# The eight-bit feed-forward of a four-layer block: scaling its weights and normalising its input on GpSimd during the attention before it, and one block with single sequences

### What is the reference?

```python
x = x + _L0_xattn_ref(_layernorm(x), ctx, ctx, ...)
x = x + _L0_ffn_ref(_layernorm(x), clip_x, clip_down, w_gate, w_up, w_down)
x = x + _L1_xattn_ref(...)   # and so on to layer 3
```

```python
def _act_fake_quant(x, clip_factor):
    scale = sigmoid(clip_factor) * max(abs(x)) / 127
    return clip(round(x / scale), -128, 127) * scale
def _weight_fake_quant(w):
    scale = max(abs(w), axis=1, keepdims=True) / 127
    return clip(round(w / scale), -128, 127) * scale
xq = _act_fake_quant(x, clip_x[0])
h = silu(xq @ _weight_fake_quant(w_gate).T) * (xq @ _weight_fake_quant(w_up).T)      # 704 wide
y = _act_fake_quant(h, clip_down[0]) @ _weight_fake_quant(w_down).T
```

### Which lines change?

Four things are done.

The 14 weight chunks are scaled on POOL instead of ACT, inside L0a: ten of them in the steps 13 to 15, the other four after POOL's last step. Their factors are made by DVE in two lots, in step 12 and at the end of step 15.

For sequences 0 to 13, DVE aggregates the statistics two steps after the sequence's own step, and POOL makes the reciprocal standard deviation (by a power of -0.5) and a normalised copy (`EarlyMax.take_in`), so that DVE can take the largest magnitudes of pairs of sequences at the end of L0a (`EarlyMax.reduce`, seven of them). In L0f only sequences 14 and 15 are normalised before the global maximum; the others are normalised again by DVE, four in front of it and the rest between scaling and clipping of the quarters.

In L0f PE turns gate and up without a wait for the scaling and the down weights only after the global maximum; ACT loads the Silu table at the start. DVE's and POOL's steps in L0a are all written out singly.

The two blocks of L0f become one, and its second part runs over single sequences: in step b ACT scales sequence b+1 and copies b; DVE clips b+1, scales the result of b-1, takes the statistics of b-2 and adds b-1.

```diff
@@ attention(), POOL: one step, and the sweep
+                    if kind == PLAIN:
+                        done = st.at(-2)
+                        if 13 <= st.b < NB:
+                            beside[0].put_magic(pool, 0, 10 * (st.b - 13) // 3, 10 * (st.b - 12) // 3)
+                        if done and done.b < EarlyMax.COUNT:
+                            beside[2].take_in(pool, g, done.b)
-                sweep(pool, step)
+                if kind == PLAIN:
+                    for b in range(-2, NB + 2):
+                        step(FixedStep(b, NB))
+                    beside[0].put_magic(pool, 1, *FakeQuantWeights.LOTS[1])
+                else:
+                    sweep(pool, step)
@@ attention(), DVE: one step
                         mine(prev, 3)
+                        if kind == PLAIN and st.b == NB:
+                            beside[2].reduce(dve, 0, 4)
                         piece(cur, least, 1)
...
                         piece(cur, least, 3)
+                        if kind == PLAIN:
+                            done = st.at(-2)
+                            if st.b == 12:
+                                beside[0].factors(dve, 0)
+                            if done and done.b < EarlyMax.COUNT:
+                                beside[2].aggregate(dve, g, done.b)
...
                         mine(cur, 0)
                         piece(last, norm_out)
                         piece(nxt, add_q)
                         mine(cur, 1)
+                        if kind == PLAIN and st.b == NB:
+                            beside[2].reduce(dve, 4, 5)
                         piece(last, add_out)
+                        if kind == PLAIN and st.b == NB:
+                            beside[2].reduce(dve, 5, EarlyMax.LUMPS)
...
                         if cur and (not isinstance(cur.b, int) or cur.b >= 2):
                             beside[0].row_max(dve, g, cur.b - 2)
+                        if st.b == NB - 1:
+                            beside[0].factors(dve, 1)
@@ new class
+class EarlyMax:
+    COUNT, LINKS = 14, 4
+    LUMPS = COUNT // 2
+    def aggregate(self, dve, g, b):
+        dve.wait_ge(self.s_stats, b + 1)
+        dve.bn_aggr(g.kept_mv[:, b, :], g.stats[:, b, :]).then_inc(self.s_aggr, 1)
+    def take_in(self, pool, g, b):
...
+        pool.wait_ge(self.s_aggr, b + 1)
+        link(1, pool.tensor_scalar(base, g.kept_mv[:, b, 1:2], 1.0, LN_EPS, ALU.mult, ALU.add))
+        link(2, pool.tensor_scalar(minus, g.kept_mv[:, b, 0:1], -1.0, 0.0, ALU.mult, ALU.add))
+        link(3, pool.tensor_tensor(rstd, base, g.minus_half[:, :], ALU.pow))
+        link(4, pool.tensor_scalar(self.xt[:, b, :], g.x[:, b, :], minus, rstd, ALU.add, ALU.mult))
+    def reduce(self, dve, lo, hi):
+        for n in range(lo, hi):
+            dve.wait_ge(self.s, self.LINKS * 2 * (n + 1))
+            dve.tensor_reduce(self.top[:, n:n + 1], self.xt[:, 2 * n:2 * n + 2, :], AX.XY, ALU.max,
+                              apply_absolute_value=True)
@@ class FakeQuantWeights
+    LOTS = ((0, 10), (10, 2 * FC0 + DC))
...
+    def put_magic(self, pool, n, lo, hi):
+        pool.wait_ge(self.s_inv, n + 1)
+        for k in range(lo, hi):
+            pool.tensor_scalar(self.chunk(k), self.chunk(k), self.inv[:, k:k + 1], MAGIC, ALU.mult, ALU.add)
@@ fake_quant_ffn(), PE
-                    if k % 4 == 0:
-                        pe.wait_ge(s_w2, k // 4 + 1)
...
+                for k in range(GATE_UP):
+                    turn_w(k)
...
                 gm1.tensor(pe, g, half_col[:, 0:1], s_col, 1)
+                for k in range(GATE_UP, NL):
+                    turn_w(k)
@@ fake_quant_ffn(), ACT
-                ln.scalar_start(act)
-                act.wait_ge(q8.s_inv, 1)
-                put_magic(0, FC0)
-                put_magic(FC0, 2 * FC0)
-                put_magic(2 * FC0, 2 * FC0 + DC)
                 act.activation(act_scale[:, 0:1], w["clip_x"], ACT.Exp, scale=-1.0).then_inc(s_sc, 1)
                 act.activation(act_scale[:, 1:2], w["clip_down"], ACT.Exp, scale=-1.0).then_inc(s_sc, 1)
+                load_table(act, g, ACT.Silu)
@@ fake_quant_ffn(), DVE
+                dve.tensor_reduce(amax[:, 0:1], early.top, AX.X, ALU.max).then_inc(s_amax, 1)
...
+                dve.wait_ge(s_rstd, 1)
+                normalise(LATE, NB)
...
                 dve.tensor_reduce(half_col[:, 0:1], amax[:, :], AX.X, ALU.max).then_inc(s_col, 1)
+                normalise(0, TG)
...
                     dve.tensor_scalar(part, part, act_scale[:, 5:6], MAGIC, ALU.mult, ALU.add).then_inc(s_dr, 1)
+                    if q < NG - 1:
+                        normalise(TG * (q + 1), min(TG * (q + 2), LATE))
@@ fake_quant_ffn(), second part on ACT (PE and DVE alike)
-                sweep_pairs(act, step)
+                for b in range(-1, NB + 2):
+                    step(FixedStep(b, NB))
```

More of the change, by code:

```diff
@@ L341, in _ @@
                 dve.memset(g.nmagic[:, :], -MAGIC)
+                dve.memset(g.minus_half[:, :], -0.5)
                 dve.wait_ge(s_const, 6)
@@ L507, in attention @@
         SETS = 4 if pruned else 2
+        if kind == PLAIN:
+            beside[2].place(sec)
         if kind == MIXED:
@@ L887, in _ @@
                 sweep(act, step, ahead=first_step)
-                if kind != MIXED:
+                if kind not in (MIXED, PLAIN):
                     load_table(act, g, ACT.Sqrt)
@@ L1091, in _ @@
                     fill()
-                    sweep(dve, step, ahead=0, behind=2)
+                    if kind == PLAIN:
+                        for b in range(NB + 2):
+                            step(FixedStep(b, NB))
+                    else:
+                        sweep(dve, step, ahead=0, behind=2)
 QMAX = 127.0
@@ L1289, in _, with step @@
                 gm2.tensor(pe, g, half_col[:, 1:2], s_col, 2)
+                def step(st):
+                    cur = st.at(0)
+                    if not cur:
+                        return
+                    s, before = cur.s, cur.earlier(2)
+                    pe.wait_ge(s_hq[s], cur.v)
+                    if before:
+                        pe.wait_ge(s_yt[s], before.v)
+                    for f in range(FC0):
+                        mm = pe.matmul(banks[s][:, 0:D], hq[:, s, f, :], wdT[:, f, :], start=(f == 0),
+                                       stop=(f == FC0 - 1))
+                    mm.then_inc(s_y[s], 1)
+                for b in range(-1, NB + 2):
+                    step(FixedStep(b, NB))
             @block.scalar
@@ L1314, in _ @@
                     ps = banks[k % 6][:, 0:3 * P]
-                    take_off(k, dst, ps if k < 8 else ps.rearrange("p (m n) -> p m n", m=3))
-                load_table(act, g, ACT.Silu)
+                    take_off(k, dst, ps if k < GATE_UP else ps.rearrange("p (m n) -> p m n", m=3))
                 for i in range(NG):
@@ new lines, in _, with step @@
+                dve.tensor_tensor(act_scale[:, 6:7], top, act_scale[:, 3:4], ALU.mult).then_inc(s_down, 1)
+                dve.wait_ge(s_down, 1)
+                dve.reciprocal(act_scale[:, 7:8], act_scale[:, 6:7]).then_inc(s_down, 1)
+                dve.tensor_scalar(sd_row[:, :], sd_row[:, :], act_scale[:, 6:7], None, ALU.mult).then_inc(s_down, 1)
+                def step(st):
+                    nxt, old, done = st.at(1), st.at(-1), st.at(-2)
+                    if nxt:
+                        hb = h[:, :, bass.ts(nxt.b, P)]
+                        dve.wait_ge(s_hr[nxt.s], nxt.v)
+                        dve.tensor_scalar(hb, hb, MAGIC + QMAX, MAGIC - QMAX - 1.0, ALU.min, ALU.max
+                                          ).then_inc(s_hc[nxt.s], 1)
+                    if old:
+                        s = old.s
+                        if at_first(old):
+                            dve.wait_ge(s_down, 3)
+                        dve.wait_ge(s_y[s], old.v)
+                        dve.tensor_tensor(yt[:, s, :], banks[s][:, 0:D], sd_row[:, :], ALU.mult).then_inc(s_yt[s], 1)
+                    if done:
+                        dve.wait_ge(s_x[done.s], done.v)
+                        apart(dve, g)
+                        dve.bn_stats(g.stats[:, done.b, :], g.x[:, done.b, :])
+                    if old:
+                        dve.wait_ge(s_yt[s], old.v)
+                        dve.tensor_tensor(g.x[:, old.b, :], yt[:, s, :], g.x[:, old.b, :], ALU.add).then_inc(s_x[s], 1)
@@ L1454, in bitlinear_ffn, with at_first @@
+                def at_first(q):
+                    return isinstance(q.b, int) and q.b == 0
+                for b in range(-1, NB + 2):
+                    step(FixedStep(b, NB))
 def bitlinear_ffn(nc, g, w, q3):
@@ L2608, in program @@
         setup(nc, g, a, first)
-        attention(nc, g, "L0a", PLAIN, w0, None, ["L0_xattn"], later, (q8, q3))
-        fake_quant_ffn(nc, g, f0, q8, q3)
+        attention(nc, g, "L0a", PLAIN, w0, None, ["L0_xattn"], later, (q8, q3, early))
+        fake_quant_ffn(nc, g, f0, q8, q3, early)
```

185 lines of the change are left out of this document (90 added, 95 removed).

### What did one profiled run look like?

One profiled execution on the slowest core, in us unless ns is written; L12 is line 12 of the kernel. 1 busy time (PEld: TensorE's weight loads), 2 busy tenths in 40 slices (PEclk: granted clock), 3 DMA queues, 4 the chain that ended last, 5 costly groups with the idle time before them and its releaser, 6 DMA issues. The chain is left out here.

```text
span 1178.6 us, 28078 instructions
## 1 busy us (share of the span) xinstructions
PE 1010.9 (86%) x9206; PEld 827.6 (70%) x9206; DVE 893.8 (76%) x2532; ACT 751.8 (64%) x2800; POOL 246.1 (21%) x467
## 2 busy tenths in 40 slices
PE   3999976667999985677999998999999898889997
PEld 3788855245787762455777767999998786667775
DVE  4798977976888877996777773765665798689996
ACT  2787878495888876986777773221121454579996
POOL 2232310002222211433223220000000121423331
PEclk8899986958999998878999997999999899699999
DMA  7340000000000000002322000000000110000000
GB/s 238 96 153 14 18 1 1 1 0 19 15 14 13 14 2 1 1 0 90 83 86 76 13 6 1 1 0 0 0 0 1 33 33 10 1 15 14 13 14 19
DMA packets 44667, 32.66 MB, mean 28 GB/s; under 512 B 16424, under 2 KB 43696, under 8 KB 44592
## 3 DMA queue, kind: packets, MB, share of 16 engines
q1 hardware_dynamic: 44592, 31.72, 9.0%
HBM read 23.32 MB, written 2.10 MB: 22 GB/s over the span
## 5 line engine op out<-in xcount | busy, mean ns | idle before, releaser
L820 ACT ACTIVATE L1a_pr<-L1a_scores,L1a_nm 128x128 f32<-128x128 f32 x256 | 93.1, 417 | 4.5 <-DVE L1a_nm L897 3.7
L820 ACT ACTIVATE L2a_pr<-L2a_scores,L2a_nm 128x128 f32<-128x128 f32 x256 | 90.9, 393 | 5.4 <-DVE L2a_nm L897 5.4
L820 ACT ACTIVATE L0a_pr<-L0a_scores,L0a_nm 128x128 f32<-128x128 f32 x256 | 90.9, 392 | 2.3 <-DVE L0a_nm L897 2.3
L820 ACT ACTIVATION_READ_ACCUMULATOR L1a_pr<-L1a_scores,L1a_nm 128x1 f32 x256 | 65.4, 255 | 0.0
L897 DVE TENSOR_REDUCE L2a_nm<-L2a_scores 128x4 f32<-128x512 f32 x64 | 42.2, 682 | 24.6 <-PE L2a_scores L666 24.6
L1851 PE MATMUL L2f_inner<-L2f_taT,L2f_loraBT 128*128 128x128 f32 x512 | 59.7, 275 | 0.9 <-DVE L2f_hs L2003 0.9
L1923 ACT COPY L2f_xTb<-L2f_xT 128x256 f32<-128x256 f32 x16 | 6.3, 409 | 84.5 <-PE L2f_inner L1840 84.5
L1840 PEld LDWEIGHTS L2f_inner<-L2f_xTb,L2f_wiT 128*128 128x128 f32 x512 | 58.3, 192 | 1.5 <-ACT L2f_loraBT L1807 1.1
L1840 PE MATMUL L2f_inner<-L2f_xTb,L2f_wiT 128*128 128x128 f32 x512 | 58.6, 275 | 0.9 <-ACT L2f_loraBT L1807 0.9
L820 ACT ACTIVATION_READ_ACCUMULATOR L2a_pr<-L2a_scores,L2a_nm 128x1 f32 x256 | 59.3, 232 | 0.0
L1851 PEld LDWEIGHTS L2f_inner<-L2f_taT,L2f_loraBT 128*128 128x128 f32 x512 | 58.4, 192 | 1.1 <-issue 1.1
(11 more groups left out here) (611 smaller groups left out, 3161.5 us busy)
## 6 DMA issues: line engine op xcount, KB each, us to landing
setup_ctx_nat<-in_ctx SPq DMA_DIRECT2D x4, 512.0 KB, 5.6
x_all<-in_x SPq DMA_DIRECT2D x1, 2048.0 KB, 12.5
L0a_ctxT<-ctxT_all SPq DMA_DIRECT2D x16, 128.0 KB, 2.0
L_ffn_w_w<-in_L_ffn_w SPq DMA_DIRECT2D x2, 1024.0 KB, 7.3
L1a_ctxT<-ctxT_all SPq DMA_DIRECT2D x16, 128.0 KB, 2.0
L2a_ctxT<-ctxT_all SPq DMA_DIRECT2D x16, 128.0 KB, 2.0
L3a_mem<-in_ctx SPq DMA_DIRECT2D x16, 128.0 KB, 2.1
out<-x_all SPq DMA_DIRECT2D x16, 128.0 KB, 1.7
```

Of the source, the lines that this page charges most:

```text
L820: ex = act.activation(pr[q.s][:, j, h, :], S[j][:, h * P:h * P + P], ACT.Exp, bias=nm[q.s][:, j, h:h + 1], scale=-1.0, accum_out=ls[q.s][: ...
```

### How fast was the old version?

| | us |
|---|---|
| median of three runs | 1178.22 |
| lowest and highest | 1176.28, 1178.74 |
| span of the profiled execution, first to last instruction | 1178.6 |
| PE busy | 1010.9 (86%) |
| DVE busy | 893.8 (76%) |
| ACT busy | 751.8 (64%) |
| POOL busy | 246.1 (21%) |

### What was expected?

PE was taken to bound L0a, a serial chain L0f's head, ACT its second part. Terms -9.1 - 1.9 + 0.4 + 0.3 + 1.9 = -8.4 us gave 1169.8 us, range 1165.5 to 1175.0.

### Faster or slower?

Change in run time: -1.0%.

The changed kernel takes 1163.98 us (median of 1162.34 to 1165.62), the kernel before 1177.25: ratio 0.9897, 95% interval 0.9880 to 0.9914. Run twice more beside the kernel before it gave 0.9895 (0.9870 to 0.9919) and 0.9894 (0.9878 to 0.9909). Over all executions the mean is 1164.8 against 1177.0, so the change brings 12.2 us, not the 8.4 of the sum. 1163.98 lies outside the range 1165.5 to 1175.0, and so does the mean; of the two repeats one has its median inside (1165.64), the other not (1165.05). The direction was right, the size too small.

What follows compares the result with a forecast made beforehand.

Steps and rivals of the forecast that it cites:

- "h", the ramp: Rest of L0f's first part, from first clip to last maximum over h; no change in length assumed, 0.
- Point 1: L0f's head: weight scaling and most normalisations leave it, so the first clip comes earlier, -9.1 us.
- rival B: PE's ramp runs warm and DVE's hole hides all aggregations: -11 us, 1167 us; chance 0.13.
- Point 2: L0f's second part: one block and single sequences remove the boundary and ACT's waits, -1.9 us (-1.4 to -2.6).
- Points 3, 4 and 6: L0a: DVE aggregations +0.4 us, step 12 factors +0.3; POOL's added work 0; POOL and DVE don't meet at SBUF's lock.
- rivals C and D: C: POOL and DVE meet in L0a, 1173 to 1175 us, 0.11; D: slow power makes POOL bound L0a, about 1188, 0.05.
- Point 5: L0a's tail on DVE: last factors and added maxima lengthen it, +1.9 us (1.5 to 2.6).
- Rivals A and E: A: PE cold in head or aggregations cost full 0.2, about 1172 us, 0.16; E: ACT's take-offs pace PE, 1175, 0.05.

Runs made afterwards that it cites:

- before with idle work: Kernel before, with TensorE transposes that nobody reads put into its idle times in L0f's head: 1173.99 us, ratio 0.9968.
- GpSimd's work twice: Changed kernel with a second, unread normalisation and power on GpSimd for each of the 14 sequences in L0a: 1166.39 us, ratio 0.9894.
- the halves: Changed kernel with only the weights' side of the head change: 1173.35 us, ratio 0.9961; with only the early maximum: 1175.18 us, ratio 0.9982.

### Why was the prediction right or wrong?

Before and after are the means of the first table. To tail, head and "h" of the changed kernel I add the two profiles with the old second part, whose code up to the factor is the same: tail 9.49, head 9.48, "h" 37.58 (three at 36.41, two at 39.3).

```
us                    predicted  measured  cold pair   first profile after, mean before
L0a's steps (3)         +0.7        0           0                    0
tail (5)                +1.9       +1.1        +1.6                 +0.7
head (1)                -9.1      -10.6       -10.1                -10.8
"h", the ramp            0         -1.3        +0.4                 -2.5
second part (2)         -1.9       -1.75       -2.4                 -1.4
sum                     -8.4      -12.6       -10.4                -14.0
```

The cold pair is the first profile of before with the second of the changed kernel; both have the last row maximum at 166.60 and are cold in tail and ramp. In the second part they aren't alike: it is cold in before (0.54 in the earlier trace rows) and mostly warm in that profile, as the granted clock (the number after the busy times) shows for the changed kernel's first and second profile:

```profile
221.07:252.69 31.62, 23.20 (x96) 11.92 (x96) 26.92 (x82) 29.51 (x34) 0.00 (x0) 0.51 0.00 0
227.60:258.31 30.71, 15.15 (x96) 8.78 (x96) 25.81 (x81) 29.51 (x34) 0.00 (x0) 0.87 0.00 0
```

Cold against cold the second part gives 1.5 (33.08 against 31.62), and the like-clock sum is then -9.5. The last column sets a changed kernel that is warm in tail and ramp against a before that is cold there. Warm against warm, with the run of before with idle work as the other side, the tail costs 1.65 again (9.11 against 7.46) and "h" is equal (36.41 in both). So at like clock the change itself brings some 9.5 to 10 us. What is left of the 12.2, some 2 to 3 us, fits a changed kernel that is warm more often, but that can't be counted from so few profiles. That the sum of 12.6 comes near the 12.2 of the time is in part luck: the whole spans of the three unedited profiles are 14.3 us shorter on average than the two of before.

**Point 1, the head: the largest miss, 1.0 to 1.6 us.** The step that failed is "18 took 4.49 us cold, so they end at t0 + 4.5". Weight loads of TensorE in before, in the timeline:

```profile
179.67 2.42 PEld L1251 LDWEIGHTS L0f_bank<-ident,L_ffn_gate_up 128*128 128x128 f32 x12 [7.39 <-ACT L_ffn_gate_up L1297]
182.62 1.14 PEld L1251 LDWEIGHTS L0f_bank<-ident,L_ffn_gate_up 128*128 128x128 f32 x6 [0.52 <-ACT L_ffn_gate_up L1297]
```

The row of 18 held a wait of 0.52 us for ScalarE, which the change takes away. Cold transposes without a wait cost 0.21 us each (12 in 2.56 and 20 in 4.24, in the rows of the clock below), not 0.25: 18 are 3.8 us. In the changed kernel's second profile that is the whole miss of this step: 3.8 and the 1.7 of the prediction give 5.5, and the maximum's transpose came at t0 + 5.52. In the first profile the clock rose earlier as well, 3.1 us behind the start and not 4.4, and the transpose came at t0 + 4.95; the prediction had t0 + 6.2. All 24 took 4.87 and 4.30. The way from there to the first clip took 4.3 us in both, 0.3 less than summed. That PE and not DVE decides was right (DVE waits 0.97 to 1.54 us for it), and the down weights moved ahead of the maximum showed it. The first product stood at t0 + 15.02 and + 15.59, where the text had some 16.4.

**The ramp: the premise that failed is that before's low clock there stays.** The sum put this term at nothing, as if the clock were a constant of the stretch; it differs between executions of one code. The granted clock in the changed kernel's first profile and in its second:

```profile
173.64:176.20 2.56, 2.56 (x12) 2.56 (x13) 1.80 (x8) 2.53 (x6) 0.89 (x2) 0.50 0.00 0
176.20:178.00 1.80, 1.80 (x16) 1.80 (x15) 1.69 (x6) 1.80 (x5) 0.00 (x0) 0.86 0.00 0
176.80:178.00 1.20, 1.20 (x13) 1.20 (x12) 1.13 (x4) 1.20 (x4) 0.00 (x0) 1.00 0.00 0
186.00:192.00 6.00, 6.00 (x41) 4.16 (x40) 5.77 (x10) 5.96 (x10) 0.00 (x0) 1.00 0.00 0
```

```profile
176.66:180.90 4.24, 4.24 (x20) 4.24 (x21) 3.45 (x13) 4.21 (x10) 0.89 (x2) 0.50 0.00 0
180.90:182.00 1.10, 1.10 (x13) 1.10 (x11) 0.04 (x1) 1.10 (x3) 0.00 (x0) 1.00 0.00 0
...
188.00:194.00 6.00, 5.46 (x18) 3.36 (x19) 4.96 (x10) 2.67 (x5) 0.00 (x0) 0.50 0.00 0
```

In the first TensorE does 41 matmuls in the 6 us that decide the ramp, at 1.00; in the second 18, at 0.50. The idle time ahead of it was the same in both, 1.87 us before x's first transposes:

```profile
182.94 1.09 PE L1373 MATMUL L0f_bank<-ident,L0f_h 128*128 128x128 f32 x8 [1.87 <-DVE L0f_h L1501]
```

```profile
186.53 1.09 PE L1373 MATMUL L0f_bank<-ident,L0f_h 128*128 128x128 f32 x8 [1.87 <-DVE L0f_h L1501]
```

So idle time alone doesn't decide whether the ramp is warm. With that idle time filled the ramp was warm in both profiles that have idle work (before's and the changed kernel's), which speaks for idle time as one part of the cause. In the second profile, VectorE waits at its second product:

```profile
192.25 0.74 DVE L1509 SCALAR_TENSOR_TENSOR L0f_h<-L0f_bank,L0f_gate_up_scale,L0f_silu_gate 128x512 f32<-128x512 f32 x1
...
194.60 0.75 DVE L1509 SCALAR_TENSOR_TENSOR L0f_h<-L0f_bank,L0f_gate_up_scale,L0f_silu_gate 128x512 f32<-128x512 f32 x1 [1.61 <-ACT L0f_silu_gate L1436]
```

Both profiles of before were cold there, three of five of the changed head warm, and a sixth (GpSimd's work twice) in between. That the changed kernel is warm there more often is the likely reading of eight profiles and not more. This is rival B, which got 0.13. What it named did occur, a warm ramp and no loss in L0a's steps; its size, 2.6 us in all, was right for the ramp alone, but it comes on top of a head that was itself 1.0 to 1.6 us shorter than summed. Range and rivals had no case in which both are so.

**Point 2, the second part: right.** At like clock -1.5 to -1.7, cold or warm, against -1.9 (-1.4 to -2.6); a warm clock takes off another 0.9 (31.62 against 30.71). No ScalarE wait is left inside the part. That the tail "keeps its length" was wrong by 0.7: the last two conversions now come as one group of 1.75 us and TensorE follows cold (last conversion to last statistics 3.56 against 2.88; 2.66 in the second profile, where it is warm). The length of 30.7 was met in one profile of three, by the help of the warm clock.

**Points 3, 4 and 6, L0a's steps: the cost was nought, not 0.7.** The step in the changed kernel:

```profile
76.83 0.17 DVE L1191 BATCH_NORM_AGGREGATE kept_mv<-stats 128x2 f32<-128x6 f32 x1
77.11 0.69 DVE L540 COPY L0a_prT<-L0a_probsT 128x512 f32<-128x512 f32 x1
...
144.84 0.69 DVE L540 COPY L0a_prT<-L0a_probsT 128x512 f32<-128x512 f32 x1
```

(144.84 - 77.11) / 8 = 8.47 us, against 8.46 in the earlier trace rows; the aggregation of 0.17 lies in the hole of 0.20. The last row maximum stands at 166.60 in before and in the second profile of the changed kernel. With a warm start it stands at 164.61 in before with idle work, whose L0a is that of before, and at 164.53 in the changed kernel's first profile. The 0.3 for the scale factors in step 12 is not to be seen in it either. GpSimd's chain in the same step:

```profile
77.75 0.19 POOL L1202 TENSOR_SCALAR f_base<-kept_mv 128x1 f32<-128x1 f32 x1
...
78.30 0.55 POOL L1204 TENSOR_TENSOR kept_rstd<-f_base,minus_half 128x1 f32<-128x1 f32 x1
78.96 0.56 POOL L1205 TENSOR_SCALAR L0a_normal<-x_all,f_minus_mean,kept_rstd 128x256 f32<-128x256 f32 x1
82.65 0.76 POOL L581 TENSOR_TENSOR L0a_rlb<-L0a_rl,onesP 128x256 f32<-128x256 f32 x1 [3.13 <-DVE L0a_rl L920]
```

The power costs 0.55 us, between the bounds of 0.2 and 2.4 and below the 1 us asked for; the first one, at 52.89, took 0.56 like the others, so the price of a first call that the prediction held possible isn't there. 3.13 us of waiting are left, the chain ends at 79.52, ahead of VectorE's normalisation at 80.16, and 16.8 us more of such work cost nothing, so rivals C and D had no ground.

**Point 5, the tail: right in its mechanism.** The second profile of the changed kernel, cold here like before:

```profile
167.57 0.17 DVE L1248 TENSOR_SCALAR f_scale<-f_top 128x4 f32<-128x4 f32 x1
...
168.55 2.45 DVE L1210 TENSOR_REDUCE f_normal_top<-L0a_normal 128x1 f32<-128x512 f32 x4
...
170.92 0.41 DVE L993 TENSOR_TENSOR L0a_oT<-L0a_values,L0a_rT 128x256 f32<-128x256 f32 x1
...
174.31 1.26 DVE L1210 TENSOR_REDUCE f_normal_top<-L0a_normal 128x1 f32<-128x512 f32 x2
```

Against the earlier trace rows the output's scaling moves from 170.45 to 170.92, +0.47 for the factors (0.5 foreseen), the four reduces fill the idle time, and the last two add 1.2: 1.6 in all against 1.9, for the overrun of 0.2 isn't there. In the warm profiles TensorE's four matmuls of the output projection take 1.13 us where they took 2.07, and the tail is only 0.7 longer than the cold one of before. L0a's last VectorE instruction ends at 175.57 in the second profile, near the 176 foreseen (172.55 in the first, with its warm start).

**Rivals A and E** fell: with the changed head unedited it took 9.25 to 10.13 us, where before had 19.90. E, that ScalarE's take-offs pace the transposes, was seen nowhere: even where the down weights went ahead all 36 ran without a wait (24 in 5.08 us, then 12 in 1.47).

What stays open: what decides the clock in the ramp, and in how many executions each stage is warm. The 4 to 5 us of the first run with the old second part, and of the down weights ahead, are larger than the edited stages show, and no profile of those executions tells where the rest lies.

### What carries over to other kernels?

Where two chains run side by side, price their removal together: in the head the halves gave 3 and 2 us, the whole 10.6. Before a row is used as a price for work that will run without its neighbours, look inside the group for waits that the change removes. And don't treat TensorE's low clock as a constant of a stretch: a change that closes idle time may get the clock as well, so add that to the range on the fast side, on top of the other terms. Judge single microseconds by stages between marks, over several profiles, and compare a stage only with one at the same clock.

### What did the runs show of the hardware?

The same code spread over 8 us (1160.24 to 1168.56); in its three profiles TensorE's clock is low at different places. After resuming at a section's start TensorE reached the high clock after 3.1 us in one profile (start 173.64; 0.50 until 176.6, 1.00 from 176.8) and 4.2 us in another of the same kernel (start 176.66; 1.00 from 180.90). In these two profiles TensorE idled 1.87 us at the high clock before the same work; in the first the clock stayed up, in the second it fell about 1.2 us after that work began (186.53; 0.50 from 187.8). Stages that no edit touched differed: L1a took from 177.9 to 181.7 us between kernels, with the first instruction of the next section on VectorE as the mark. GpSimd's power of one column costs 0.55 us, of two columns 0.70. Its one-input scaling of 128x256 costs 0.48 to 0.56 (of 128x768 0.91), less than its two-input product of 128x256 at 0.76.
